# Delaying the C product by one state in a selective scan, and adding by levels

**Profiler page.** One profiled execution on the slowest core, in us unless ns is written; L12 is line 12 of the kernel. 1 busy time (PEld: TensorE's weight loads), 2 busy tenths in 40 slices (PEclk: granted clock), 3 DMA queues, 4 the chain that ended last, 5 costly groups with the idle time before them and its releaser, 6 DMA issues. The chain is left out here.

```text
span 3834.7 us, 23807 instructions; the slowest of 8 cores (3810.1 to 3834.7 us)
## 1 busy us (share of the span) xinstructions
PE 335.5 (9%) x1288; PEld 159.7 (4%) x1312; DVE 2858.1 (75%) x3374; ACT 985.8 (26%) x2270; POOL 1902.2 (50%) x1542
## 2 busy tenths in 40 slices
PE   0500000000050000000005000000001400000000
PEld 0200000000020000000002000000000200000000
DVE  4568888888647888888863788888885388888888
ACT  0023333333003333333300333333330033333332
POOL 0056666666106666666600666666660066666666
PEclk9855555555575555555557555555555755555555
DMA  4120000000221000000022000000002300000000
GB/s 144 34 66 11 11 11 11 12 11 11 90 56 44 11 11 11 11 11 11 11 90 77 23 11 11 12 11 11 11 11 90 94 11 11 11 11 11 11 10 10
DMA packets 96294, 108.94 MB, mean 28 GB/s; under 512 B 11060, under 2 KB 76724, under 8 KB 93752
## 3 DMA queue, kind: packets, MB, share of 16 engines
q1 hardware_dynamic: 96120, 107.42, 9.4%
HBM read 90.33 MB, written 17.05 MB: 28 GB/s over the span
## 5 line engine op out<-in xcount | busy, mean ns | idle before, releaser
L439 DVE TENSOR_TENSOR_SCAN p<-p,hst,db_sb 128x512 f32<-128x512 f32 x1024 | 1318.3, 1287 | 101.8 <-POOL db_sb L387 101.8
L417 POOL TENSOR_TENSOR db_sb<-u_sb,arena 128x512 f32<-128x512 f32 x896 | 1115.8, 1267 | 0.0
L404 ACT ACTIVATE p<-dt_sb,a_sb 128x512 f32<-128x512 f32 x1024 | 703.1, 691 | 1115.3 <-DVEq L444 968.3
L387 POOL TENSOR_TENSOR db_sb<-u_sb,arena 128x512 f32<-128x512 f32 x128 | 159.0, 1264 | 1570.4 <-DVEq L379 1570.4
L453 POOL TENSOR_TENSOR h_all<-h_all 128x512 f32<-128x512 f32 x512 | 645.9, 1262 | 347.5 <-DVEq L450 347.5
L448 DVE TENSOR_TENSOR h_all<-p,arena 128x512 f32<-128x512 f32 x1024 | 707.3, 691 | 116.8 <-DVEq L444 4.6
L470 DVE TENSOR_TENSOR h_all<-h_all 128x512 f32<-128x512 f32 x448 | 310.0, 692 | 138.6 <-POOL h_all L453 97.3
L504 PE MATMUL p<-idf,y_sb 128*128 128x128 f32 x256 | 69.6, 427 | 2946.0 <-DVEq L489 2946.0
L362 ACT ACTIVATE sp_st<-p,bvec_sb 128x512 f32<-128x512 f32 x64 | 44.0, 688 | 764.2 <-PE p L350 682.2
L373 DVE TENSOR_TENSOR u_sb<-dt_sb,xnT 128x512 f32<-128x512 f32 x64 | 44.3, 693 | 244.4 <-ACT dt_sb L365 244.4
L409 ACT ACTIVATE hst<-p 128x1 f32<-128x1 f32 x896 | 153.2, 171 | 101.2 <-DVEq L450 7.2
(11 more groups left out here) (60 smaller groups left out, 592.1 us busy)
## 6 DMA issues: line engine op xcount, KB each, us to landing
arena<-x SPq DMA_DIRECT2D x16, 2048.0 KB
arena<-bcs SPq DMA_DIRECT2D x128, 256.0 KB
xres<-xh SPq DMA_DIRECT2D x256, 64.0 KB
out<-outsb SPq DMA_DIRECT2D x256, 64.0 KB, 1.8
arena<-wcat SPq DMA_DIRECT2D x1, 3584.0 KB
h_all<-dtw SPq DMA_DIRECT2D x1, 1024.0 KB
wsb<-bcs SPq DMA_DIRECT2D x4, 256.0 KB
h_all<-eb SPq DMA_DIRECT2D x1, 512.0 KB
```

Source lines behind the costliest of these rows:

```text
L387: gi = G.tensor_tensor(db_sb[:, (k & 3) * TB : (k & 3) * TB + TB], u_sb[:, dsl], arena[:, k * TB : (k + 1) * TB], Op.mult)
L404: m_da[n] = act.inc(A.activation(pda[:], dt_sb[:, dsl], AF.Exp, bias=0.0, scale=a_sb[:, dc * N + n : dc * N + n + 1]))
L417: gi = G.tensor_tensor(db_sb[:, (k & 3) * TB : (k & 3) * TB + TB], u_sb[:, dsl], arena[:, k * TB : (k + 1) * TB], Op.mult)
L439: V.tensor_tensor_scan(psc[:], pda[:], db_sb[:, (n & 3) * TB : (n & 3) * TB + TB], hst[:, dc * N + n : dc * N + n + 1], Op.mult, Op.add)
```

**Starting point.**

| what | value |
|---|---|
| time, median of 3 | 3832.66 us (3830.21 to 3834.18) |
| profiled execution, its own time | 3836.24 us |
| its span, slowest core (fastest core) | 3834.7 us (3810.1 us) |
| VectorE busy | 2858.1 us, 75% |
| GpSimd busy | 1902.2 us, 50% |
| ScalarE busy | 985.8 us, 26% |
| TensorE busy | 335.5 us, 9% |
| scan (L439) | 1318.3 us, 1024 of 1287 ns |
| C product (L448) | 707.3 us, 1024 of 691 ns |
| seven additions (L470) | 310.0 us, 448 of 692 ns |

**Computes.**

```python
dA = jnp.exp(dt[..., None] * A)                       # A = -exp(A_log), 16 states
dBx = dt[..., None] * B[:, :, None, :] * x[..., None]
def step(h, inp):
    dA_t, dBx_t, C_t = inp
    h = dA_t * h + dBx_t
    y = jnp.einsum('bdn,bn->bd', h, C_t)
    return (h, y)
...
y = jnp.moveaxis(ys, 0, 1) + D * x
...
x = x + _L0_attn_ref(xn, ...) + _L0_ffn_ref(xn, ...)
```

**Change tried.** The C product of state n-1 is now issued after the scan of state n, instead of the product of state n directly behind its own scan; the last state has both products behind it. Each scan from n = 2 on also waits for the C product n-2, which read the same PSUM bank. ScalarE's copies and their waits are as they were. The seven additions wait once for each of three levels (four, two, one) instead of once for each addition.

```diff
@@ -436,25 +436,30 @@
                     V.wait_ge(gp.h, m_gp[(g, n)])
                 elif (g, -n) in m_gp:
                     V.wait_ge(dve.h, m_gp[(g, -n)])
+                if n >= 2:
+                    V.wait_ge(dve.h, m_hc[n - 2])
                 V.tensor_tensor_scan(psc[:],
                                      pda[:],
                                      db_sb[:, (n & 3) * TB : (n & 3) * TB + TB],
                                      hst[:, dc * N + n : dc * N + n + 1],
                                      Op.mult, Op.add)
                 m_scan[(g, n)] = dve.inc(V.engine_nop())
-                if USE_GPSIMD and (g - 1, 100 + n // 2) in m_gp:
-                    V.wait_ge(gp.h, m_gp[(g - 1, 100 + n // 2)])
-                V.wait_ge(dve.h, m_scan[(g, n)])
-                V.tensor_tensor(h_all[:, n * TB : (n + 1) * TB], psc[:],
-                                arena[:, (16 + n) * TB : (17 + n) * TB], Op.mult)
-                m_hc[n] = dve.inc(V.engine_nop())
-                if USE_GPSIMD and par == 1:
-                    G.wait_ge(dve.h, m_hc[n])
-                    gi = G.tensor_tensor(
-                        h_all[:, (n - 1) * TB : n * TB],
-                        h_all[:, (n - 1) * TB : n * TB],
-                        h_all[:, n * TB : (n + 1) * TB], Op.add)
-                    m_gp[(g, 100 + n // 2)] = gp.inc(gi)
+                for nc_ in ([n - 1] if n >= 1 else []) + ([n] if n == N - 1 else []):
+                    pscc = (p1, p3)[nc_ & 1]
+                    if USE_GPSIMD and (g - 1, 100 + nc_ // 2) in m_gp:
+                        V.wait_ge(gp.h, m_gp[(g - 1, 100 + nc_ // 2)])
+                    V.wait_ge(dve.h, m_scan[(g, nc_)])
+                    V.tensor_tensor(h_all[:, nc_ * TB : (nc_ + 1) * TB], pscc[:],
+                                    arena[:, (16 + nc_) * TB : (17 + nc_) * TB],
+                                    Op.mult)
+                    m_hc[nc_] = dve.inc(V.engine_nop())
+                    if USE_GPSIMD and (nc_ & 1) == 1:
+                        G.wait_ge(dve.h, m_hc[nc_])
+                        gi = G.tensor_tensor(
+                            h_all[:, (nc_ - 1) * TB : nc_ * TB],
+                            h_all[:, (nc_ - 1) * TB : nc_ * TB],
+                            h_all[:, nc_ * TB : (nc_ + 1) * TB], Op.add)
+                        m_gp[(g, 100 + nc_ // 2)] = gp.inc(gi)
             for n in (N - 2, N - 1):
                 A.wait_ge(dve.h, m_hc[n])
                 m_hst[n] = act.inc(A.activation(
@@ -465,12 +470,14 @@
 
             if USE_GPSIMD:
                 V.wait_ge(gp.h, m_gp[(g, 100 + 7)])
-                for a, b2 in ((0, 2), (4, 6), (8, 10), (12, 14), (0, 4),
-                              (8, 12), (0, 8)):
-                    dve.inc(V.tensor_tensor(h_all[:, a * TB : (a + 1) * TB],
-                                            h_all[:, a * TB : (a + 1) * TB],
-                                            h_all[:, b2 * TB : (b2 + 1) * TB],
-                                            Op.add))
+                for lvl in (((0, 2), (4, 6), (8, 10), (12, 14)),
+                            ((0, 4), (8, 12)), ((0, 8),)):
+                    for a, b2 in lvl:
+                        li = V.tensor_tensor(h_all[:, a * TB : (a + 1) * TB],
+                                             h_all[:, a * TB : (a + 1) * TB],
+                                             h_all[:, b2 * TB : (b2 + 1) * TB],
+                                             Op.add)
+                    dve.inc(li)
                     V.wait_ge(dve.h, dve.v)
```

**Effect.** Change in run time: +9.1%.

The changed kernel took 4181.79 us (median of 8 runs, 4177.64 to 4187.94) against 3831.38 us (8 runs, 3829.65 to 3836.36) beside it: a ratio of 1.0914, 95% interval 1.0902 to 1.0926, so 350.4 us or 9.1% slower.

The account below looks back on a forecast made before the run. VectorE was taken to bound the loop over states. Per block, 5.1 to 6.1 us lost less 0.75 saved, times 64 blocks, gave 275 to 340 us more: 4135 us, range 4060 to 4190.

Parts of the forecast that it names:

- What bounds the loop: Loop over the 16 states: VectorE is the limit, scan, product, scan, product with no slack, 2.02 us a step.
- The main cause: Loop over states: ScalarE's copy n-2 between product n-2 and scan n lies open, 5.1 to 6.1 us more a block.
- if the scan did not feel the copy: Strongest way to the other side: steps of 1.82 us, time about 3586 us; faster was given 0.03.
- the hop to ScalarE and back: Each of 14 steps, product end to scan start: 0.10 until the copy, 0.17 of copy, 0.24 to 0.31 back.
- The gain inside the step: Scan to product: the 0.11 us bubble goes and the product overlaps the scan's end, 1.40 becomes about 1.21 us.
- The additions: Tree of seven additions: four of six gaps lose their wait, 0.80 becomes 0.61 us, saving 0.75 us a block.
- GpSimd and ScalarE keep up: Loop over states: both engines have room in a longer step; no size given.
- The size: Whole kernel: 275 to 340 us more, lower half likelier, as further satisfied waits may be hidden.
- the way back: ScalarE's copy end to VectorE's scan start: 0.24 to 0.31 us, with three waits behind the releasing one.
- the prediction's own sum for a block: One block: 5.1 to 6.1 us more in the state loop, less 0.75 us in the additions, net 4.3 to 5.3.

**Why the prediction was right, and where its number fell short.**

**What bounds the loop.** The prediction said that VectorE is the limit, scan, product, scan, product, 2.02 us a step. Right: with the same instructions and durations, only the distances between VectorE's instructions moved the time, by +350 us in the changed kernel and by -255 us where the same order ran over three banks (3578.5 against 3834.1 us). Both times include the additions by levels.

**The main cause.** It said that the copy of the last scan column, which ran under the next scan, would lie open, because product n-2 now stands directly in front of scan n, while scan n still waits for the copy, and the copy for the product. That is the cause of the loss. The page of the changed kernel has 468.8 us of VectorE's idle time in front of the scan, 804 times 0.58 us, released by the copy; the page before has none of it. With the copies left out, so that no state is carried on, the kernel took 3753.3 us instead of 4181.8. With the copies kept and the scans spread over three banks, so that a scan waits for the copy of three states before, it took 3578.5 us; the prediction had put the time at about 3586 us if the scan did not feel the copy. The product's delay is thus not slow by itself; with two banks it leaves no room for the hop to ScalarE and back.

Why the copy cannot simply start with the product: both read the same bank. The Trainium skill, PSUM — Partial Sum Buffer, section PSUM bank collisions raise a hardware error, says that two engines must not access one bank in the same quadrant of partitions at once, reads included. No run here shows it; a copy that waits for the scan alone was not tried on the chip.

**The gain inside the step.** It said that the product behind an independent scan starts after 1.21 us instead of 1.40. Right: 1.21 in every kernel with the delayed product. This 0.19 us a step was real, but the hop took 0.66 (1.27 from product to scan instead of 0.61).

**The additions.** It put four gaps without a wait at 0.75 us a block. Measured: 5.46 to 4.69 us, 0.77, and 51 us less over the program when this part alone was made. So the delayed product alone costs about 400 us, an estimate: the 350 us of the whole change and these 51 that the additions gave back.

**GpSimd and ScalarE keep up.** Right: in the changed kernel both have more idle time than before (GpSimd busy 1901.4 of 4186.4 us instead of 1902.2 of 3834.7, ScalarE 917.6 instead of 985.8). With three banks, at a step of 1.81 us, GpSimd still did not hold VectorE up inside a block.

**The size.** This is where the number fell short: the forecast was 4135 us, the time 4181.8, within the range of 4060 to 4190 but near its end, and the 350 us are past the 275 to 340 us that its sum gave. The mis-sized term is the way back from the copy's end to the scan's start. The prediction gave 0.24 to 0.31 us and held the lower half for likelier, as further satisfied waits (waits for something that has already happened) might be hidden. The one tested was not: the way back is 0.31 us with three waits behind the releasing one. With one of the three taken out, the wait for the product that the copy already implies, it is 0.24 us and the kernel took 4120.1 us. With 0.31 the prediction's own sum for a block is +5.3 us, and 5.24 was measured. Another 16 us lie outside that sum, in blocks some 0.35 us longer than the rest and in the stretches ahead of the blocks. Of the scans, 29 waited 0.93 us instead of 0.58 (27.1 us in all), about 10 us more. What makes them and some blocks 0.35 us longer stays open, and the kernel before has such blocks too.

**What to carry to other kernels.**

When instructions are reordered on the engine that limits, look at what other engines release it: an order that hides one latency can shorten the distance between a producer and the return of its result, and a hop to another engine and back (here 0.10 + 0.17 + 0.31 us) then lies open in each step. Delaying a consumer by one step needed one buffer more in the ring: two banks gave +350 us and three gave -255 us for the same order and the same additions. Drop waits that another one already implies: one dropped gave about 62 us. To put the wait that is released last directly in front of its instruction is an idea that follows from this; it was not tried.

**What the runs showed of the hardware.**

- A VectorE addition of 128x512 f32 that waits for the one just before it starts 0.80 us after it, one that does not wait 0.61 us after it. The 0.19 us were paid where the data did not depend on each other too: taking out four waits of six in the additions saved 51 us in 256 places.
- Satisfied waits on VectorE were hidden while an instruction before them still ran: with three banks four of them stand between a product and the next scan, and the distance is 0.61 us, as between two additions with none. But one that followed the wait released last cost 0.07 us: one wait in 896 places was worth about 62 us (4181.8 to 4120.1).
- VectorE's busy time fell by 43 us in the kernel that was 350 us slower, with the same instructions. Overlapping time counts once, so more overlap reads as less work: the seven additions were busy 286.8 us with 448 instructions of 687 ns, which are 307.8 us end to end. Distances from start to start show what an instruction costs.
